# Attention of the second sequence, first W_proj steps and one sums step placed elsewhere in an 8-core FFN kernel

### Which function is being tuned?

```python
# x: 16 x 2048 x 1024 float32
x = x + attention(layernorm(x), w_qkv, w_o)   # one head; the softmax is over an axis of length 1,
                                              # so every row gets w_o @ (w_v @ (sum of the normalised rows))
h = layernorm(x) @ sign_round(W_fc).T         # weights in -1, 0, 1: round(W / mean|W|), clipped
h = layernorm(gelu(h)) * ln_w + ln_b          # 4096 wide
x = x + h @ sign_round(W_proj).T
```

### What was edited?

`J_QP` goes from 30 to 29, so the first W_proj tile is rounded in step 29 of block 0. In proj(0) the tile group tg 1 of step 0 is computed behind groups 0 and 2 of step 1, and `sums(0)` comes in step 4 rather than in step 0. In block 1 the order of VectorE changes from e4, s0, s1, e5, s2, s3, e6, e7 (e an epilogue by tile number, s a `second_batch`) to e4, s0, e5, s1, s2, e6, s3, e7. In block 2 the w_v products come ahead of epilogue 8 (before: behind it), and epilogue 9 stays behind the w_o products; epilogue 8 comes between the two. TensorE's matmul with ones is moved from the end of tile 8 into it, at step `J_SUM` = 12.

```diff
 
 SCAN_AT = (1, 3, 5, 7, 9, 11, 12, 13, 15, 17, 19, 20, 21, 23, 25, 27)
 J_GP = 28
-J_QP = 30
+J_QP = 29
 N_QP0 = NJ - J_QP
 J_SUM = 12
 LA = 4
@@ -579,14 +579,8 @@
                 if b == 0:
 
                     O = [P[0], P[1], FB[:, 0:1024]]
-                    for j in range(NJ):
-                        tensor.wait_ge(v_g, j + 1)
-                        tensor.wait_ge(a_sp, j + 1)
-                        if j == 0:
-                            tensor.wait_ge(a_gelu, NJ)
-                        for tg in (0, 2, 1) if j == 0 else range(3):
-                            if j == 0 and tg == 1:
-                                tensor.wait_ge(v_s2, NJ)
+                    def step_0(j, groups):
+                        for tg in groups:
                             last = None
                             for s in range(2):
                                 for hh in range(2):
@@ -597,7 +591,22 @@
                                                          skip_group_check=True)
                             if j == 31:
                                 last.then_inc(p_proj, 1)
+
+                    for j in range(NJ):
+                        tensor.wait_ge(v_g, j + 1)
+                        tensor.wait_ge(a_sp, j + 1)
                         if j == 0:
+                            step_0(j, (0,))
+                            tensor.wait_ge(a_gelu, NJ)
+                            step_0(j, (2,))
+                        elif j == 1:
+                            step_0(j, (0, 2))
+                            tensor.wait_ge(v_s2, NJ)
+                            step_0(0, (1,))
+                            step_0(1, (1,))
+                        else:
+                            step_0(j, range(3))
+                        if j == 4:
                             sums(0)
 
                     tensor.wait_ge(v_rc3, 1)
@@ -653,14 +662,13 @@
                                                          skip_group_check=True)
                             if tg == 0 and j == J_SUM:
                                 sums(b)
+                                if b == 2:
+                                    tensor.wait_ge(v_acc, 16)
+                                    for hh in range(2):
+                                        done = tensor.matmul(out=F[hh], lhsT=ones, rhs=ATT1[:, 512 * hh:512 * hh + 512],
+                                                             start=True, stop=True)
+                                    done.then_inc(p_svb, 1)
                         last.then_inc(p_proj, 1)
-                    if tg == 0:
-                        if b == 2:
-                            tensor.wait_ge(v_acc, 16)
-                            for hh in range(2):
-                                last = tensor.matmul(out=F[hh], lhsT=ones, rhs=ATT1[:, 512 * hh:512 * hh + 512],
-                                                     start=True, stop=True)
-                            last.then_inc(p_svb, 1)
                     if b == 2 and tg == 1:
                         tensor.wait_ge(v_v, 2)
                         spread(vcol, FB[:, 0:1024], p_vb)
@@ -1015,10 +1023,10 @@
                 if b + 1 < NB:
                     for g in range(4):
                         ln2_lo(4 * b + 4 + g)
-                epilogue(4 * b)
+                if b != 2:
+                    epilogue(4 * b)
                 if b == 1:
                     second_batch(0)
-                    second_batch(1)
                 if b == 2:
                     vector.wait_ge(p_svb, 1)
                     vector.tensor_copy(out=ATT1[:], in_=FB[:, 0:1024])
@@ -1028,10 +1036,12 @@
                         vector.wait_ge(s, v)
                         attend(XR[at_ring[("wa", n)] % 4][:], ATT1[:], vcol, n).then_inc(v_wa, 1)
                     vector.drain().then_inc(v_v, 1)
-                epilogue(4 * b + 1)
+                    epilogue(4 * b)
+                if b != 2:
+                    epilogue(4 * b + 1)
                 if b == 1:
+                    second_batch(1)
                     second_batch(2)
-                    second_batch(3)
                 if b == 2:
                     vector.wait_ge(p_vb, 2)
                     for n in range(8):
@@ -1039,7 +1049,10 @@
                         vector.wait_ge(s, v)
                         attend(XR[at_ring[("wa", 8 + n)] % 4][:], FB[:, 0:1024], acol, n).then_inc(v_wa, 1)
                     vector.drain().then_inc(v_a, 1)
+                    epilogue(4 * b + 1)
                 epilogue(4 * b + 2)
+                if b == 1:
+                    second_batch(3)
                 if b == 2:
                     vector.wait_ge(p_ab, 2)
                     vector.tensor_copy(out=ATT1[:], in_=FB[:, 0:1024]).then_inc(v_att, 1)
```

### What did one profiled run look like?

One profiled execution on the slowest core, in us unless ns is written; L12 is line 12 of the kernel. 1 busy time (PEld: TensorE's weight loads), 2 busy tenths in 40 slices (PEclk: granted clock), 3 DMA queues, 4 the chain that ended last, 5 costly groups with the idle time before them and its releaser, 6 DMA issues.

```text
span 1925.2 us, 23966 instructions; the slowest of 8 cores (1917.8 to 1925.2 us)
## 1 busy us (share of the span) xinstructions
PE 1848.0 (96%) x8602; PEld 846.0 (44%) x8602; DVE 1132.7 (59%) x1752; ACT 509.1 (26%) x718; POOL 33.9 (2%) x67
## 2 busy tenths in 40 slices
PE   6299899999999997999999999999999999999999
PEld 3144444444444443444444444444444444444444
DVE  5888746677577776267723776157732777247611
ACT  0379651232133310033101331023210331023200
POOL 0000000000000000000000000000000000000000
PEclk9689999999999998999999999999999999999999
DMA  9955594300642028200231005100041003200010
GB/s 292 335 176 177 184 283 131 108 1 1 184 135 75 1 64 229 79 23 1 68 108 44 1 1 150 48 22 1 26 150 44 1 1 88 66 22 1 1 44 22
DMA packets 54853, 163.13 MB, mean 85 GB/s; under 512 B 6224, under 2 KB 20688, under 8 KB 52816
## 3 DMA queue, kind: packets, MB, share of 16 engines
q1 hardware_dynamic: 45664, 128.57, 21.9%
q0 software_dynamic: 9072, 33.03, 4.9%
HBM read 130.12 MB, written 31.46 MB: 84 GB/s over the span
## 4 chain that ended last, share of the span: by engine, by line
PE 79%; DVE 6%; DMA 5%; ACT 3%; DVEq 3%; issue 3%; SPq 1%; ACTq 0%; POOLq 0%
PE FB L571 39%; PE PB L649 33%; PE PB L593 3%; DMA WF<-wf 2%; PE FB L495 2%; DVE G L968 1%; PE FB L593 1%; DVE S L966 1%; ACT GTQ L419 1%; ACT GTQ L426 1%; DMA blocks<-TR 1%; DMA XR<-blocks 1%; DVEq L702 1%; DVEq L677 0%; PE FB L469 0%
## 5 line engine op out<-in xcount | busy, mean ns | idle before, releaser
L571 PE MATMUL FB<-LT,QF 128*128 128x512 f16 x4096 | 885.5, 379 | 0.4 <-DVE XE L790 0.3
L649 PE MATMUL PB<-QP,G 128*128 128x512 fp8e4 x3584 | 778.7, 380 | 2.3 <-DVE XE L813 2.3
L571 PEld LDWEIGHTS FB<-LT,QF 128*128 128x128 fp8e4 x4096 | 400.6, 98 | 483.9 <-issue 1.3
L649 PEld LDWEIGHTS PB<-QP,G 128*128 128x128 f16 x3584 | 350.7, 98 | 425.3 <-issue 6.2
L419 ACT ACTIVATE GTQ<-FB 128x512 f32<-128x512 f32 x256 | 152.4, 595 | 863.1 <-DVE G L968 434.0
L954 DVE TENSOR_SCALAR G<-GTQ,lnw_c 128x512 f16<-128x512 f32 x256 | 124.3, 486 | 187.5 <-ACT GTQ L419 187.5
L813 DVE SCALAR_TENSOR_TENSOR XE<-PB,small,XE 128x1024 f32<-128x1024 f32 x28 | 35.9, 1284 | 297.7 <-PE PB L649 296.0
L965 DVE TENSOR_TENSOR S<-S,GTQ 128x512 f32<-128x512 f32 x248 | 171.5, 692 | 66.0 <-ACT GTQ L426 64.5
L968 DVE SCALAR_TENSOR_TENSOR G<-GTQ,lnw_c,G 128x512 f16<-128x512 f32 x256 | 190.9, 746 | 0.0
L966 DVE TENSOR_TENSOR S<-S,GTQ 128x512 f32<-128x512 f32 x217 | 148.5, 684 | 0.0
L426 ACT ACTIVATE GTQ<-GTQ 128x512 f32<-128x512 f32 x224 | 141.1, 630 | 25.3 <-DVE S L963 3.9
(11 more groups left out here) (147 smaller groups left out, 737.5 us busy)
## 6 DMA issues: line engine op xcount, KB each, us to landing
XR<-wp SPq DMA_DIRECT2D x64, 512.0 KB, 5.6
XR<-x SPq DMA_DIRECT2D x48, 512.0 KB, 5.9
XE<-x POOLq DMA_DIRECT2D x32, 512.0 KB, 3.8
out<-XE POOLq DMA_DIRECT2D x31, 512.0 KB, 3.0
WF<-wf SPq DMA_DIRECT2D x15, 1024.0 KB, 31.6
blocks<-TR SPq DMA_DIRECT2D x28, 512.0 KB, 4.6
XR<-blocks SPq DMA_DIRECT2D x112, 128.0 KB, 3.8
XS<-x SPq DMA_DIRECT2D x12, 512.0 KB, 12.0
```

Of the source, the lines that this page charges most:

```text
L571: last = tensor.matmul(out=F[j % 4], lhsT=QF[:, j, 128 * d:128 * d + 128], rhs=LT[:, s, d, :], start=(d == 0 and s == 0), stop=(d == 7 and ...
L649: last = tensor.matmul(out=P[tg % 2][:, 512 * hh:512 * hh + 512], lhsT=G[:, j, s, 128 * tg:128 * tg + 128], rhs=QP[:, j, 512 * hh:512 * hh ...
```

### How fast was the old version?

| | before |
|---|---|
| time, median of 3 runs | 1923.92 us (1923.6 to 1924.25) |
| profiled execution: its own time, span of its slowest core | 1926.77 us, 1925.2 us |
| TensorE matmul (PE) busy | 1848.0 us, 96% |
| VectorE (DVE) busy | 1132.7 us, 59% |
| ScalarE (ACT) busy | 509.1 us, 26% |
| DMA, mean | 85 GB/s |
| chain that ended last | PE 79%, DVE 6%, DMA 5%, ACT 3% |

### What happened to the run time?

The edit hardly moved the run time (-0.49%).

The changed kernel takes 1914.38 us (median) where the kernel before takes 1923.66 us in the same call. The ratio is 0.9951, with a 95% interval of 0.9935 to 0.9966: faster by 0.49%, some 9.3 us. A second timing, given with the experiments, has 0.9945 (0.9925 to 0.9964). In some executions the cores of one half of the chip run at a lower clock; the ratios and the times of the experiments leave these out, and of the one profile that shows it only cores 0 to 3 are read.

A forecast was written before the change was run, and what follows sets the result against it. TensorE was taken to bound the kernel, standing still only where it waits for other engines. Savings of 3.4 us in proj(0), 3.9 in block 1 and 5.2 in block 2 sum to 12.5 us, giving 1911.5 us, range 1907 to 1918.

The forecast's parts named there:

- time saved at TensorE reaches the end: Whole kernel: all later work follows TensorE, so the summed savings of 12.5 us should shorten the total time.
- proj(0), forecast 3.4 us: Start of proj(0): waits of 2.70 us for the first W_proj sign and 1.62 us for row sums go; 3.4 us saved.
- the second sign: Start of proj(0): the next W_proj sign is not quite in time, put at 0.8 us of remaining cost.
- Block 1, forecast 3.9 us: Last tile of block 1: its 2.25 us wait and its slow 29.47 us run (undisturbed 27.79) both go; about 3.9 us.
- the lowered clock goes with the pause: Block 1's last tile: taking 29.47 us instead of 27.79 was read as a lowered clock behind the pause.
- Block 2, forecast 5.2 us: Block 2: w_v products start earlier, without competing transfers; tile 10 starts at about 752.5 instead of 757.88, saving 5.2 us.
- The way to a slower time: Attention parts wait back to back, VectorE reaches block 2 some 12 us late, TensorE stalls about 9 us: 1927 us; slower 0.03.

### Why was the prediction right, and where it was 3 us off?

The main cause of the 9.3 us: TensorE, which bounds the kernel, stands still less in three places, because other engines now do first what it waits for. W_proj's first tile is rounded a step earlier, the epilogue that the last tile of block 1 needs stands behind one attention part instead of two, and in block 2 the w_v products come ahead of an epilogue and its transfers. All later work follows TensorE. Between the two traces, in the mean of the eight cores, the start of proj(0) gave 3.4 us, block 1 1.9 us, and block 2 5.9 us; the 11.2 us of this sum are more than the 9.3 us of the timings, which is taken up at the end of this section. With each part put back alone in the changed kernel, its own stage lost the time again: 3.8 us, 1.6 us, and 5.5 to 6.4 us (against the two traces of the changed kernel).

That time saved at TensorE reaches the end was right: behind block 2 every block takes 221.30 us before and after, and between the two profiled cores the 12.4 us that block 3 starts earlier are the 12.3 us by which the span is shorter.

**proj(0), forecast 3.4 us: right.** The forecast let the wait for the sign of the first W_proj tile and the wait for the row sums vanish, and had a later sign come late. Measured 3.4 us (from the first fc step to the matmuls behind proj(0), 199.4 to 196.0 us). The wait of 2.70 us for the first sign is gone, that of 1.62 us for the row sums too, and the second sign costs 0.64 us where 0.8 was put. With the rounding alone put back, the length is 199.0 us: 3.0 us are due to rounding one step earlier, and 0.4 us are left for the new tile order and the later sums, which were not put back alone. The 2.70 and the 1.62 us do not simply add up: in the kernel before, core 1 waits only 0.16 us for the row sums, since the matmuls behind its first pause run slowly (1.86 us for four, else 1.03), and its length is the same 199.3 us.

**Block 1, forecast 3.9 us: right mechanism, and the right size for one core only.** As forecast, the last tile waited for an epilogue behind two attention parts, and a slow tile followed; both are gone. On the core that the forecast was read from, block 1 became 4.1 us shorter. But that is the slowest core of one execution. Here is TensorE's timeline of two other cores of the kernel before, first core 0, then core 2:

```profile
544.81 27.79 PE L649 MATMUL PB<-QP,G 128*128 128x512 fp8e4 x128 [0.79 <-DVE XE L813]
```

```profile
499.74 73.11 PE L649 MATMUL PB<-QP,G 128*128 128x512 fp8e4 x338
```

Core 0 waits 0.79 us and then runs at its usual speed; core 2 does not wait at all. Only two cores of eight had the slow tile. By core, block 1 was longer than the undisturbed 221.30 us by 0 to 4.1 us, 1.9 in the mean; with block 1's order alone put back it was longer by 0 to 4.0 us, 1.6 in the mean. That the lowered clock goes with the pause was right for the profiled core. TensorE in the two stretches behind its pause, kernel before; the columns are the stretch, its length, the busy time, the granted clock, the DMA share and GB/s.

```profile
546.90:550.40 3.50, 3.45 (x9) 0.53 0.82 275
550.40:576.00 25.60, 25.60 (x120) 1.00 0.43 118
```

The clock is 0.53 first, the lower of the two levels (1.2 of 2.4 GHz) nearly throughout, and then 1.00. The Trainium skill, "TensorE: Matmul & The Clock Gate", Part 1, names two states of the clock gate, 4 of 8 pulses at 1.2 GHz and 8 of 8 at 2.4 GHz; these rows agree, with means close to one half and at 1.

**Block 2, forecast 5.2 us: right, slightly small.** Measured 5.9 us in the mean, and 5.5 us up to the start of tile 10 on the profiled cores. The forecast had the w_v products start one epilogue (4 us) earlier, free of the transfers of epilogue 8 (its store and the load behind it). The traces show both, in the mean of the eight cores: the copy that opens the products comes 4.7 us earlier behind the start of block 2 (155.6 instead of 160.4 us), and VectorE's waits for w_v rows fall from 5.3 to 3.1 us. Together these are the 6.9 us by which TensorE's pause falls (8.9 to 1.9 us); block 2 gains about 1 us less than that, as tile 10 now waits itself (1.9 us in the mean), while the spread became quicker (2.3 instead of 3.7 us). That the transfers cause the second part is shown by the old order with only that store, and so the load behind it, held back: the waits for rows fell from 5.9 to 3.2 us, and block 2 from 238.3 to 236.0 us. As forecast, the rows keep arriving late: on the slowest core of the kernel after the products wait 3.9 us for them (0.49 + 1.62 + 0.47 + 0.75 + 0.60), about as much as TensorE's remaining pause of 4.00 us. And tile 10 now waits for epilogue 8, as forecast: 0.44 us there, 2.17 us on most cores.

**The way to a slower time did not come about.** It wanted the attention parts to wait for their rows back to back, and VectorE to reach block 2 some 12 us late. Parts 1 and 2 do stand back to back, but on the slowest core part 2 waits only 0.55 and 0.86 us for rows. VectorE begins block 2 8.4 us behind TensorE (577.31 against 568.90), before 9.0 us; TensorE does not wait in block 2's fc.

**The sum, forecast 1911.5 us, measured 1914.38 us.** The step that was off is the subtraction. The forecast added three savings, 12.5 us, read from the slowest core of a profiled execution that took 1926.77 us, and took them off the median of 1923.92 us, which that execution exceeds by 2.85 us. Taken off its own execution they give 1914.3 us. On the two profiled cores the three terms measure 3.3, 4.1 and 5.1 us. That the sum meets the measured time to 0.1 us is luck in part: by the forecast's own rows the first term is 3.5 us (2.70 + 1.62 - 0.8) and the third 5.4 us (757.88 to 752.5), not 3.4 and 5.2.

The profiled execution was long in the mean of its cores and not only on its slowest. The mean span of its eight cores is 1922.1 us; in 19 timed executions of the kernel before it is 1918.5 to 1921.4 us, 1920.1 in the mean, and in seven of the changed kernel 1911.1. So a usual execution gains 9.0 us on the mean core, close to the 9.3 us of the timing, and the lengths read between the two traces are some 2 us too long for it. Of the three stages the start of proj(0) takes nearly the same time on all cores (199.3 to 199.7 us), while block 1 varies by 4 us and block 2 from 235.2 to 239.6 us; so the 2 us are likely in these two, but no trace of a second execution of the kernel before shows it.

### What carries over to other kernels?

Where one engine bounds the kernel, look for what it waits for in the few places where another engine's program order puts unrelated work ahead of the piece that it needs; where that work has slack, moving it gives the wait back, and here the gain stayed to the end. Read such a wait on all cores before it is priced, in more than one execution where there is one, and take it off the time of the same execution: here the pause differed from core to core by up to 2.25 us, and the slowest core of the profile had the longest one in block 1. After such a move look for the next wait in the row, here the rows of w_v and the epilogue that moved behind the products.

### What did the runs show of the hardware?

A pause of the same length does not always lower TensorE's clock. In the kernel after, tile 10 waited 2.17 us for its epilogue on cores 4 and 6. The stretch behind that wait, by engine with the granted clock (the figure ahead of the DMA share), first core 4, then core 6:

```profile
741.20:744.70 3.50, 3.48 (x12) 1.36 (x12) 3.50 (x7) 0.00 (x0) 0.54 (x1) 0.68 0.70 212
```

```profile
744.80:748.00 3.20, 3.20 (x16) 1.42 (x17) 3.20 (x7) 0.00 (x0) 0.54 (x1) 1.00 0.52 179
```

Core 4's mean is 0.68, most of the stretch at the lower level, and its tile takes 29.47 us; core 6 stays at 1.00, with 27.79 us. The price of a pause of some 2 us was thus either the pause alone or 1.7 us more, and the two cores run the same program. Their pauses ahead of the spread differ, 0.42 us on core 4 and 2.97 us on core 6, but do not sort the cases: behind the same 2.17 us a pause of 1.07 us went with a tile of 27.79 us (core 7), and one of 1.09 us, in the kernel with proj(0) put back, with 29.47 us (core 3). The Trainium skill, "TensorE: Matmul & The Clock Gate", Part 1, says that the monitor's window is free-running and does not start with the kernel; such a phase would do this, but no run here shows the window.

A store and a load of 0.5 MB each, issued by GpSimd, lengthened the waits for a stream of eight rows of w_v, issued by SyncE on another queue, from 3.2 to 5.9 us in the mean of eight cores (one execution each).
